# Twelve chunks of W loaded in three parts over seven DMA engines

### What is the reference?

```python
pairs = np.array(list(itertools.combinations(range(F), 2)), dtype=np.int32)
pi, pj = (pairs[:, 0], pairs[:, 1])
xi = x[:, pi, :]          # x: (2048, 24, 128)
xj = x[:, pj, :]
p = jnp.einsum('bpe,pef->bpf', xi, W) * xj    # W: (276, 128, 128)
```

### Which lines change?

The chunks 12, 15, ..., 45 of W (all of them go to the same slot) are each loaded by three transfers in place of one. The first covers partitions 0 to 118, the other two the remaining nine: 2 and 7, 3 and 6, or 4 and 5 of them in turn. A transfer of 119 partitions is spread over seven DMA engines with 17 partitions each. Each transfer adds 16 to the slot's semaphore, and the wait for a chunk counts the parts of all chunks loaded to the slot so far. The other chunks, the fields and the stores are as before.

```diff
+PARTED = range(12, 48, 3)
+PARTS = ((0, 119, 121, 128), (0, 119, 122, 128), (0, 119, 123, 128))
...
+        def w_parts(c):
+            cuts = PARTS[c // 3 % len(PARTS)] if c in PARTED else (0, P)
+            return [slice(lo, hi) for lo, hi in zip(cuts, cuts[1:])]
+
+        def w_landed(c):
+
+            return sum(16 * len(w_parts(k)) for k in range(c % W_SLOTS, c + 1, W_SLOTS))
...
             def load_w(c):
                 act.wait_ge(w_split, W_CHUNK * (c - W_SLOTS + 1))
-                act.dma_start(w_sb[c % W_SLOTS][:], w[:, c * W_CHUNK:(c + 1) * W_CHUNK, :]).then_inc(
-                    w_loaded[c % W_SLOTS], 16)
+                for rows in w_parts(c):
+                    act.dma_start(w_sb[c % W_SLOTS][rows], w[rows, c * W_CHUNK:(c + 1) * W_CHUNK, :]).then_inc(
+                        w_loaded[c % W_SLOTS], 16)
...
                 if q % W_CHUNK == 0:
-                    act.wait_ge(w_loaded[c % W_SLOTS], 16 * (c // W_SLOTS + 1))
+                    act.wait_ge(w_loaded[c % W_SLOTS], w_landed(c))
```

### What does the profiler show before the change?

One profiled execution on the slowest core, in us unless ns is written; L12 is line 12 of the kernel. 1 busy time (PEld: TensorE's weight loads), 2 busy tenths in 40 slices (PEclk: granted clock), 3 DMA queues, 4 the chain that ended last, 5 costly groups with the idle time before them and its releaser, 6 DMA issues.

```text
span 814.7 us, 9242 instructions
## 1 busy us (share of the span) xinstructions
PE 768.9 (94%) x3312; PEld 624.3 (77%) x3312; DVE 687.6 (84%) x587; ACT 163.2 (20%) x409; POOL 266.3 (33%) x379
## 2 busy tenths in 40 slices
PE   6999999999999989979989898999999999999994
PEld 4888888888888768767777676778888888888883
DVE  3999999899998868868777786899999999999894
ACT  5322222212221111202211222131221212212200
POOL 6643333323332231313313332342332333223310
PEclk9999999999999989999999999999999999999998
DMA  8999999999999999999999999999999999999997
GB/s 344 427 430 426 426 430 428 428 429 425 427 429 426 431 426 426 430 426 416 407 402 401 406 401 366 393 387 409 411 429 426 418 425 429 415 425 432 427 421 309
DMA packets 37773, 337.46 MB, mean 414 GB/s; under 512 B 4192, under 2 KB 4192, under 8 KB 14048
## 3 DMA queue, kind: packets, MB, share of 16 engines
q1 hardware_dynamic: 25488, 299.64, 87.0%
q10 hardware_dynamic: 12240, 37.23, 12.3%
HBM read 47.45 MB, written 289.41 MB: 413 GB/s over the span
## 4 chain that ended last, share of the span: by engine, by line
PE 59%; DMA 31%; DVE 6%; issue 1%; POOL 1%; ACT 0%; DVEq 0%
DMA out_dram<-pages 31%; PE prod_ps L287 20%; PE prod_ps L288 20%; PE prod_ps L289 20%; DVE pages L384 5%; DMA pages<-x_dram 0%; DVE x_lo L359 0%; POOL x_lo L251 0%; POOL w_lo L243 0%; DVE pages L389 0%; ACT x_hi L328 0%; DVEq L161 0%
## 5 line engine op out<-in xcount | busy, mean ns | idle before, releaser
L384 DVE TENSOR_TENSOR pages<-prod_ps,pages 128x1024 f32<-128x1024 f32 x550 | 646.5, 1217 | 88.7 <-DMA out_dram<-pages 64.5
L287 PE MATMUL prod_ps<-x_hi,w_hi 128*128 128x512 f32 x1104 | 436.5, 395 | 34.2 <-DVE pages L384 20.0
L288 PE MATMUL prod_ps<-x_lo,w_hi 128*128 128x512 f32 x1104 | 433.4, 393 | 0.0
L289 PE MATMUL prod_ps<-x_hi,w_lo 128*128 128x512 f32 x1104 | 433.2, 392 | 0.0
L243 POOL TENSOR_TENSOR w_lo<-w_sb,w_hi 128x128 fp32r<-128x128 f32 x276 | 131.7, 478 | 492.7 <-ACT w_hi L315 492.7
L287 PEld LDWEIGHTS prod_ps<-x_hi,w_hi 128*128 128x128 f32 x1104 | 209.3, 190 | 92.0 <-issue 32.4
L289 PEld LDWEIGHTS prod_ps<-x_hi,w_lo 128*128 128x128 f32 x1104 | 209.3, 190 | 44.5
L288 PEld LDWEIGHTS prod_ps<-x_lo,w_hi 128*128 128x128 f32 x1104 | 209.6, 190 | 41.9
L315 ACT CAST w_hi<-w_sb 128x128 fp32r<-128x128 f32 x276 | 82.2, 299 | 598.2 <-PE prod_ps L289 596.2
L251 POOL TENSOR_TENSOR x_lo<-pages,x_hi 128x512 fp32r<-128x512 f32 x99 | 136.0, 1376 | 31.2 <-ACT x_hi L328 28.0
L328 ACT CAST x_hi<-pages 128x512 fp32r<-128x512 f32 x132 | 81.8, 622 | 27.6 <-PE prod_ps L289 14.0
## 6 DMA issues: line engine op xcount, KB each, us to landing
out_dram<-pages SPq DMA_DIRECT2D x117, 2048.0 KB, 18.9
out_dram<-pages SPq DMA_DIRECT2D x41, 1024.0 KB, 12.1
pages<-x_dram ACTq DMA_DIRECT2D x19, 1024.0 KB, 11.8
w_sb<-w_dram ACTq DMA_DIRECT2D x66, 256.0 KB, 9.8
pages<-x_dram SPq DMA_DIRECT2D x8, 1024.0 KB, 15.2
pages<-x_dram SPq DMA_DIRECT2D x4, 256.0 KB, 4.0
out_dram<-pages SPq DMA_DIRECT2D x4, 256.0 KB, 9.4
w_sb<-w_dram SPq DMA_DIRECT2D x3, 256.0 KB, 5.4
```

Source lines behind the costliest of these rows:

```text
L287: nc.tensor.matmul(prods[:, cols(b)], hi[:], x_hi[g % X_SLOTS][:], start=True, stop=False)
L288: nc.tensor.matmul(prods[:, cols(b)], hi[:], x_lo[g % X_SLOTS][:], start=False, stop=False)
L289: nc.tensor.matmul(prods[:, cols(b)], lo[:], x_hi[g % X_SLOTS][:], start=False, stop=True).then_inc(prod_ready, 1)
L384: nc.vector.tensor_tensor(page[k][:, half], prod_ps[q % 2][:, half], src[:, half], ALU.mult).then_inc(piece_done, 1)
```

### How long did it take before?

| | before |
|---|---|
| time, median of 3 runs | 816.81 us |
| the profiled execution's own time | 816.59 us |
| its span | 814.7 us |
| TensorE busy | 768.9 us (94%) |
| VectorE busy | 687.6 us (84%) |
| data moved by DMA | 337.46 MB, mean 414 GB/s |
| HBM read / written | 47.45 MB / 289.41 MB |
| chain that ended last | TensorE 59%, DMA 31%, VectorE 6% |
| W chunk from ScalarE's queue, issue to landing | median 9.8 us (66 issues) |
| store of 2 MB, issue to landing | median 18.9 us (117 issues) |

### What was expected?

Bound by TensorE at both ends and by stores in the middle; the limit moves by about 6.5 us, nearly all of it TensorE idle time, so 816.8 - 6 = 811 us, range 803.5 to 819 us.

### Faster or slower?

Change in run time: +1.1%.

| | before | after |
|---|---|---|
| median, same chip | 816.67 us (4 runs) | 825.53 us (4 runs, 824.98 to 825.98) |
| ratio | | 1.0111, 95% interval 1.0098 to 1.0123 |
| profiled execution, its span | 816.59 us, 814.7 us | 825.98 us, 824.1 us |
| TensorE busy | 768.9 us | 771.0 us |

The account below looks back on a forecast made before the run.

Parts of the forecast that it names:

- one of the nine: Stores in the middle: the laggard engine is among the nine that carry nothing of the twelve chunks, gaining 7.4 us.
- the engines were not level: DMA engines: 27 and 18 instruction packets cannot be spread evenly, so some engine lags, by some 16 us at 500 us.
- the profile's 0.2%: Instruction queues: 0.2% of 16 engines' span, read as 26 us of a single engine, some 16 us by 500 us.
- the side that gave a gain: Middle stores: with the laggard relieved, the limit moves by about 6.5 us, giving 811 us; chance 0.62 faster by over 0.2%.
- the other side: Middle stores: engines level or laggard among the seven, 9.5 us delay, two thirds reaching TensorE, 823 us; chance 0.25 slower.
- The falling rate: Between 200 and 560 us: rate falls from 428 to 410 and 389 GB/s though all engines are booked (share 1.01).

### Why was the prediction wrong?

**The slow engine is one of the seven, and not one of the nine: this step failed, and it set the sign.** Seven engines get more of the twelve chunks and nine get none of them; the prediction took it that the engine which finishes each store last is among the nine. The 16 semaphore increments of a store, one for each engine, show that from 150 to 510 us one engine alone is last at nearly every store. For a store issued at about 350 us it landed 12.1 us behind the first while the other fifteen lay within 5.3 us, and with the change it landed 18.3 us behind, with six others at 6.5 to 8.8 us. By the sizes of the parts it carries 18 partitions of each of the twelve chunks in place of 8, which is 12 x 10 x 2 KB = 246 KB, or 9.2 us at 26.7 GB/s (a sixteenth of the 428 GB/s). The kernel became 8.9 us slower. With eight chunks spread mostly over the first four engines the kernel took 815.4 us, 1.4 us less than before; with the same eight mostly over the first five it took 825.0 us. Between these two the fifth engine has 9.8 us more work at that rate, and the times differ by 9.6 us. That is the main cause: the change put more work on the one engine that the stores already waited for.

The Trainium skill, "DMA: Bandwidth & Descriptors", section "Latency and other measured facts", has engines 7 and 15 as usually the slower ones; its best guess at the cause is specific to DMA whose descriptors software generates. The trace of this kernel has only the queue kinds hardware_dynamic and instruction, so that guess need not bear on it. By the plain rule the change would have relieved both; here the slowest one is the fifth in the order in which transfers take engines, by the partition counts and by the two runs, and the measurement decides.

**That the engines were not level, and why, was right.** The prediction read 26 us of instruction packets from the profile's 0.2%, and some 16 us by 500 us. The 27 packets took 0.95 us each; the twelve up to 350 us took 11.2 us, close to the 12.1 us by which the engine trailed the first. With 2,208 more instructions for TensorE and no more data there were 35 packets, the same single engine trailed by 15.7 us, and the kernel took 821.3 us in place of 816.8. The trail is not the sum of the packets, though: before the change it was 12.7 us at most, never the 16 us that the prediction put down for it. What the rows did not say was which engine fetches the packets, and there the prediction chose the side that gave a gain.

The Trainium skill, "Runtime: NRT & Kernel Launch", section "Instruction fetch mechanics", says that instructions come in blocks of 16 KiB. The trace agrees: 27 packets of 16,384 bytes. That section calls the cost mostly hidden; in this kernel it is hidden from TensorE and not from the stores.

**The size of the other side was too small.** For the case that the slow engine is among the seven, the prediction had 9.5 us more work and two thirds of it reaching TensorE, 823 us. The work was sized well (9.2 us), but nearly the whole of it arrived (8.9 us). The other runs agree within about 1 us: the slow engine's work changed by 7.4 us and by -2.5 us with the eight chunks over five and over four engines, and the times by 8.2 and -1.4 us. The reading that fits is that the slowest engine has work queued for as long as free memory pages are short, so that its total work sets the end of this stage and no slack takes a third. The trace doesn't tell one engine's packets from another's, so that its queue never ran empty is argued and not shown.

**The falling rate was seen, but it does not tell the side.** The prediction called all engines booked in the middle (share 1.01), but between 470 and 560 us the share was 0.98 at 389 GB/s before, and 0.95 at 375 GB/s after: some engines have nothing to do while one still works. That shows that something is uneven, and not where. Why the rate was already down to 410 GB/s at a share of 1.01 between 350 and 470 us before the change was not tried.

**Late chunks and fields look like the cause and are not.** After the change ScalarE waited 16.3 us for W and 10.7 us for fields between 60 and 560 us, and at pair 96 the kernel was 13.4 us behind. In the run over the first four engines these waits were 30.1 and 27.8 us and it was 15.4 us behind at the same pair, and it ended faster than before. A likely reason is that the stores go on while TensorE stands, so that memory pages are waited for less later: VectorE waited for stores for 21.8 us in that run, against 64.5 before. That run gained 1.4 us where the slow engine's relief gives 2.5; the lateness may cost the 1 us between them, which was not separated. With the twelve chunks in two halves over all 16 engines the time was the same as before (816.4 us).

### What carries over to other kernels?

A transfer lands when its slowest engine is done, so before bytes are moved between DMA engines, find out which engine is last: its landings on the semaphore show how far it trails, and loading it or sparing it by partition counts with few divisors (85 for five engines, 68 for four) tells its place in the order in which transfers take engines. In a stage that is bound by stores, count the work of that one engine, instructions included, and not the mean of 16; a delay of TensorE in the same stage can be given back, as 15.4 us were here. A large new wait in a profile is the cause only if the delay that it makes is still there at the end of the stage.

### What was not expected?

- TensorE's own instruction stream delays the stores: it came in 27 packets of 16 KB at 0.95 us each, and eight packets more cost 4.5 us of 816.8 and moved one DMA engine from 12.1 to 15.7 us behind the first at 350 us. That the first 27 go through that engine too fits the numbers and was not seen directly.
- A field of 1 MB took 22.2 us instead of 14.9 when it was queued behind a parted chunk: of its 16 landings seven came at 19 to 22 us, as many as that chunk's large part has engines, and the other nine by 13.8 us.
- A loss of 15.4 us at one pair came back entirely within 80 pairs (to 1.2 us ahead of the kernel before).
